# A graph layer on one core: the nodes' first layer norm moved from the edge indexing into the first layer's projection

### Which function is being tuned?

```python
# N, E, H, D, C, L = (2500, 40000, 8, 64, 512, 2)
def _layernorm(x, axis=-1, eps=1e-05):
    m = jnp.mean(x, axis=axis, keepdims=True)
    v = jnp.var(x, axis=axis, keepdims=True)
    return (x - m) / jnp.sqrt(v + eps)

xn = _layernorm(x, axis=-1)
x = x + gnn(xn, edge_index, ...) + mix(xn[None], ...)[0]
x = x + ffn(_layernorm(x, axis=-1)[None], ...)[0]
...
# in gnn:
enc = x
for l in range(L):
    q = (x @ Wq[l] + bq[l]).reshape(N, H, D)
    k = (x @ Wk[l] + bk[l]).reshape(N, H, D)
    v = (x @ Wv[l] + bv[l]).reshape(N, H, D)
    a = (q[dst] * k[src]).sum(-1) * scale
    ...                                     # softmax over the edges of each destination: alpha
    agg = jax.ops.segment_sum(alpha[:, :, None] * v[src], dst, num_segments=N).reshape(N, C)
    x = agg + (x @ Ws[l] + bs[l]) + enc
```

### Which lines change?

The buffer of 20 tiles, its loads, its stores and the five normalisations leave the indexing stage. Layer 0 gets a projection function of its own. It loads each raw tile into one of three buffers, normalises it there with one-tile statistics on VectorE and a square root on ScalarE, and stores it as `xn`. TensorE transposes it from the same buffer, and GpSimd adds the bias for the base from it. All its programs are written out over the 20 tiles, without a loop on the chip. VectorE normalises the first two tiles ahead of the weights and tile i+2 at the end of turn i.

```diff
-def index_edges(nc, a, T, ordered, xn_dram):
+def index_edges(nc, a, T, ordered):
...
-        x = m.sb("x", [P, NT, C])
-        ln = LayerNorm(nc, m, GN)
-        x_in = [m.sem(f"x_in{g}") for g in range(GROUPS)]
-        padded, normed, stored = (m.sem(n) for n in ("padded", "normed", "stored"))
...
-                def rows_of(dram, g, n):
-                    return dram[g * NODES:g * NODES + n * P, :].rearrange("(t p) c -> p t c", p=P)
-
-                for g in range(GROUPS):
-                    n = GN if g < GROUPS - 1 else GN - 1
-                    sp.dma_start(x[:, g * GN:g * GN + n, :], rows_of(a["x"], g, n)).then_inc(x_in[g], 16)
-                sp.wait_ge(padded, 1)
-                sp.dma_start(x[0:LAST, NT - 1, :], a["x"][(NT - 1) * P:N, :]).then_inc(x_in[GROUPS - 1], 16)
-                for g in range(GROUPS):
-                    sp.wait_ge(normed, (g + 1) * GN)
-                    sp.dma_start(rows_of(xn_dram, g, GN), x[:, g * GN:(g + 1) * GN, :]).then_inc(stored, 16)
-                sp.wait_ge(stored, 16 * GROUPS)
-
-            @block.scalar
-            def _(act):
-                for g in range(GROUPS):
-                    ln.root(act, g)
-
             @block.vector
-                def normalise(g):
-                    vec.wait_ge(x_in[g], 16 if g < GROUPS - 1 else 32)
-                    ln.stats(vec, lambda n: x[:, g * GN + n, :], g)
-                    ln.scale(vec, g)
-                    for n in range(GN):
-                        at = x[:, g * GN + n, :]
-                        ln.apply(vec, n, at, at).then_inc(normed, 1)
...
                 vec.nop().then_inc(counted, 1)
-                normalise(0)
                 vec.wait_ge(summed, 1)
...
                 vec.nop().then_inc(picked, 1)
-                normalise(1)
-                normalise(2)
                 vec.wait_ge(placed, 2)
...
                 vec.nop().then_inc(spread_done, 1)
-                normalise(3)
...
                 vec.nop().then_inc(ends_done, 1)
-                normalise(4)
...
+def normalise_project(nc, a, T, xn_dram, k_dram, v_dram, base_dram):
+    with ExitStack() as stack:
+        layer, XB = 0, 3
+        m = Memory(nc, stack, f"proj{layer}")
+        names = ("s", "k", "v", "q")
+        RAW = 4
+        S_, K_, V_, Q_ = range(4)
+        raw = m.sb("raw", [P, RAW, C])
+        w = m.sb("w", [P, 2, 4 * KC, C], F32R)
+        bias = m.sb("bias", [P, 4, C])
+        x = m.sb("x", [P, XB, C])
+        ln = LayerNorm(nc, m, 1)
+        enc = m.sb("enc", [P, 2, C])
+        xT = m.sb("xT", [P, 2, 2, KC, P], F32R)
+        out = m.sb("out", [P, 2, 3, C])
+        psT = [m.ps(f"psT{i}", [P, KC * P]) for i in range(2)]
+        psP = [m.ps(f"psP{i}", [P, C]) for i in range(4)]
+        w_in = [m.sem(f"w_in{i}") for i in range(RAW)]
+        bias_in = m.sem("bias_in")
+        w_highs, w_lows, xT_high = (m.sem(s) for s in ("w_highs", "w_lows", "xT_high"))
+        x_in = [m.sem(f"x_in{b}") for b in range(XB)]
+        xn_out = [m.sem(f"xn_out{b}") for b in range(XB)]
+        padded, normed = m.sem("padded"), m.sem("normed")
+        kv_out = [m.sem(f"kv_out{b}") for b in range(2)]
+        base_out = [m.sem(f"base_out{b}") for b in range(2)]
+        turned, xT_ready, projected, ready, split, biased = (
+            m.sem(s) for s in ("turned", "xT_ready", "projected", "ready", "split", "biased"))
+        qp = T["q_parts"]
+        with nc.Block() as block:
+            @block.sync
+            def _(sp):
+                def load(i):
+                    if i < NT - 1:
+                        sp.dma_start(x[:, i % XB, :], a["x"][i * P:(i + 1) * P, :]).then_inc(x_in[i % XB], 16)
+                    else:
+                        sp.wait_ge(padded, 1)
+                        sp.dma_start(x[0:LAST, i % XB, :], a["x"][i * P:N, :]).then_inc(x_in[i % XB], 16)
+                def store(i):
+                    sp.wait_ge(normed, i + 1)
+                    sp.dma_start(xn_dram[i * P:(i + 1) * P, :], x[:, i % XB, :]).then_inc(xn_out[i % XB], 16)
+                for i in range(XB):
+                    load(i)
+                for j, n in enumerate(names):
+                    for k in range(KC):
+                        i = j * KC + k
+                        if i >= RAW:
+                            sp.wait_ge(w_lows, i + 1 - RAW)
+                        sp.dma_start(raw[:, i % RAW, :], a[f"L0_gnn_W{n}"][layer, k * P:(k + 1) * P, :]
+                                     ).then_inc(w_in[i % RAW], 16)
+                    sp.dma_start(bias[:, j], a[f"L0_gnn_b{n}"][layer, :].partition_broadcast(P)).then_inc(bias_in, 16)
+                store(0)
+                store(1)
+                for i in range(NT):
+                    sp.wait_ge(ready, i * 4 + S_ + 1)
+                    sp.dma_start(base_dram[i * P:(i + 1) * P, :], enc[:, i % 2, :]).then_inc(base_out[i % 2], 16)
+                    if i + 2 < NT:
+                        store(i + 2)
+                    if i + XB < NT:
+                        sp.wait_ge(turned, i + 1)
+                        sp.wait_ge(biased, i + 1)
+                        sp.wait_ge(xn_out[i % XB], i // XB * 16 + 16)
+                        load(i + XB)
+                for b in range(2):
+                    sp.wait_ge(base_out[b], 16 * (NT // 2))
+                for b in range(XB):
+                    sp.wait_ge(xn_out[b], 16 * len(range(b, NT, XB)))
+            @block.tensor
+            def _(pe):
+                def flip(i):
+                    pe.wait_ge(normed, i + 1)
+                    for k in range(KC):
+                        last = pe.transpose(psT[i % 2][:, k * P:(k + 1) * P], x[:, i % XB, k * P:(k + 1) * P], T["ident"][:])
+                    last.then_inc(turned, 1)
+                flip(0)
+                for i in range(NT):
+                    if i + 1 < NT:
+                        flip(i + 1)
+                    pe.wait_ge(xT_ready, i + 1)
+                    for j in range(4):
+                        if i:
+                            pe.wait_ge(ready, i * 4 + j - 3)
+                        else:
+                            pe.wait_ge(w_lows, (j + 1) * KC)
+                        for k in range(KC):
+                            last = product(pe, psP[j][:], [xT[:, i % 2, h, k, :] for h in range(2)],
+                                           [w[:, h, j * KC + k, :] for h in range(2)],
+                                           start=(k == 0), stop=(k == KC - 1))
+                        last.then_inc(projected, 1)
+            @block.scalar
+            def _(act):
+                def high(i):
+                    act.wait_ge(turned, i + 1)
+                    act.copy(xT[:, i % 2, 0].rearrange("p k n -> p (k n)"), psT[i % 2][:]).then_inc(xT_high, 1)
+                ln.root(act, 0)
+                ln.root(act, 1)
+                for i in range(4 * KC):
+                    act.wait_ge(w_in[i % RAW], i // RAW * 16 + 16)
+                    act.copy(w[:, 0, i, :], raw[:, i % RAW, :]).then_inc(w_highs, 1)
+                    if i == KC - 1:
+                        high(0)
+                for i in range(NT):
+                    if i + 1 < NT:
+                        high(i + 1)
+                    for j, dram in ((K_, k_dram), (V_, v_dram)):
+                        act.wait_ge(ready, i * 4 + j + 1)
+                        act.dma_start(dram[i * P:(i + 1) * P, :], out[:, i % 2, j - 1, :]).then_inc(kv_out[i % 2], 16)
+                    if i + 2 < NT:
+                        ln.root(act, i + 2)
+                for b in range(2):
+                    act.wait_ge(kv_out[b], 32 * (NT // 2))
+            @block.vector
+            def _(vec):
+                def normalise(i):
+                    vec.wait_ge(x_in[i % XB], i // XB * 16 + 16)
+                    if i:
+                        vec.wait_ge(normed, i)
+                    ln.stats(vec, lambda n: x[:, i % XB, :], i)
+                    ln.scale(vec, i)
+                    ln.apply(vec, 0, x[:, i % XB, :], x[:, i % XB, :]).then_inc(normed, 1)
+                def low(i):
+                    vec.wait_ge(xT_high, i + 1)
+                    vec.tensor_tensor(xT[:, i % 2, 1].rearrange("p k n -> p (k n)"), psT[i % 2][:],
+                                      xT[:, i % 2, 0].rearrange("p k n -> p (k n)").bitcast(F32),
+                                      ALU.subtract).then_inc(xT_ready, 1)
+                normalise(0)
+                normalise(1)
+                for i in range(4 * KC):
+                    vec.wait_ge(w_highs, i + 1)
+                    vec.tensor_tensor(w[:, 1, i, :], raw[:, i % RAW, :], w[:, 0, i, :].bitcast(F32),
+                                      ALU.subtract).then_inc(w_lows, 1)
+                    if i == KC - 1:
+                        low(0)
+                vec.wait_ge(bias_in, 16 * 4)
+                for i in range(NT):
+                    b = i % 2
+                    if i + 1 < NT:
+                        low(i + 1)
```

(44 more changed lines are left out.)

### Where does the old version spend its time?

How to read it: one execution, slowest core, us unless ns; L and a number is a source line. 1 busy time by engine, 2 the same in 40 slices (tenths; PEclk the granted TensorE clock), 3 DMA queues, 4 the chain that set the end, 5 groups by cost and what they waited for, 6 DMA issues and landing times. The chain is left out here.

```text
span 3564.2 us, 54565 instructions
## 1 busy us (share of the span) xinstructions
PE 2593.2 (73%) x11106; PEld 1798.8 (50%) x11107; DVE 2445.8 (69%) x4728; ACT 1286.2 (36%) x6512; POOL 1731.0 (49%) x1645
## 2 busy tenths in 40 slices
PE   1899667647777669966666677770778896289998
PEld 1687223225555548823322455550665664267776
DVE  6555888887777755588888777778343545855555
ACT  0101888860000010078888000002333321554444
POOL 0012777746777601177775577774002532444444
PEclk8899999979999979999998899995898998689999
DMA  3433777746777653367776577772204222211010
GB/s 115 164 116 110 209 209 210 209 125 197 224 221 223 183 186 117 106 194 209 209 209 171 146 224 221 223 219 68 95 0 139 99 93 81 98 36 36 35 42 28
DMA packets 195462, 517.07 MB, mean 145 GB/s; under 512 B 29816, under 2 KB 30690, under 8 KB 195374
## 3 DMA queue, kind: packets, MB, share of 16 engines
q0 software_dynamic: 107520, 352.41, 34.4%
q1 hardware_dynamic: 76334, 142.71, 11.6%
q10 hardware_dynamic: 11520, 20.98, 1.6%
HBM read 453.19 MB, written 62.79 MB: 145 GB/s over the span
## 5 line engine op out<-in xcount | busy, mean ns | idle before, releaser
L1121 PE MATMUL agg_psA<-agg_wv,agg_hot 128*128 128x264 f32 (+1 forms) x2688 | 652.4, 393 | 194.7 <-DVE agg_hot L1071 134.1
L761 POOL DMA_INDIRECT agg_vbuf<-v_rows,edges_src x672 | 636.9, 948 | 298.6 <-issue 177.4
L761 POOL DMA_INDIRECT score_kbuf<-k_rows,edges_src x672 | 637.6, 949 | 257.8 <-issue 163.4
L865 PE MATMUL score_psQ<-layer_q_parts,score_hotT 128*128 x2016 | 529.4, 419 | 198.7 <-DVE score_prod L829 152.9
L1121 PEld LDWEIGHTS agg_psA<-agg_wv,agg_hot 128*128 128x128 f32 x2688 | 487.0, 190 | 360.4 <-issue 298.3
L885 ACT ACTIVATE score_prod<-score_prod 128x64 f32<-128x64 f32 x2688 | 644.2, 242 | 56.2 <-DVE score_prod L829 55.6
L1081 DVE TENSOR_TENSOR agg_wv<-agg_vbuf,agg_wt 128x512 f32<-128x512 f32 x672 | 460.5, 685 | 168.2 <-DMA agg_vbuf<-v_rows,edges_src 158.6
L885 ACT ACTIVATION_READ_ACCUMULATOR score_prod<-score_prod 128x1 f32 x2688 | 505.5, 188 | 0.0
L829 DVE TENSOR_TENSOR score_prod<-score_psQ,score_kbuf 128x512 f32<-128x512 f32 x672 | 438.6, 685 | 92.6 <-DMA score_kbuf<-k_rows,edges_src 75.6
L102 PE MATMUL proj_psP<-proj_w,proj_xT 128*128 128x512 f32 x1920 | 455.3, 397 | 17.2 <-DVE proj_xT L703 9.2
L865 PEld LDWEIGHTS score_psQ<-layer_q_parts,score_hotT 128*128 128x128 bf16 x2016 | 210.7, 105 | 455.8 <-issue 303.8
(11 more groups left out here) (274 smaller groups left out, 3208.8 us busy)
## 6 DMA issues: line engine op xcount, KB each, us to landing
score_kbuf<-k_rows,edges_src POOLq DMA_INDIRECT x672, 3.7
agg_vbuf<-v_rows,edges_src POOLq DMA_INDIRECT x672, 3.7
proj_enc<-xn_rows SPq DMA_DIRECT2D x40, 256.0 KB, 3.3
base_rows<-proj_enc SPq DMA_DIRECT2D x40, 256.0 KB, 2.0
k_rows<-proj_out ACTq DMA_DIRECT2D x40, 256.0 KB, 2.1
v_rows<-proj_out ACTq DMA_DIRECT2D x40, 256.0 KB, 2.1
layer_x<-base_rows SPq DMA_DIRECT2D x40, 256.0 KB
xn_rows<-index_x SPq DMA_DIRECT2D x5, 1024.0 KB, 4.3
```

What stands on the lines that cost most here:

```text
L761: pool.indirect_dma_start(bufs[:, s % U, :], None, table, bass.IndirectOffsetOnAxis(ap=T["src"][:, s:s + 1], axis=0)).then_inc(landed[s % ...
L865: last = pe.matmul(psQ[i][:], hotT[:, j % 2, i, :], one(qp[:, k, bass.ds(d, 1), :]), start=(k == 0), stop=(k == 2))
L1121: last = pe.matmul(psA[:, bass.ds(d % 2, 1), e, 0:hi - lo].rearrange("p o w -> p (o w)"), hot[:, u, :], wv[:, u % R, lo:hi], start=False, ...
```

### What were the times without the change?

| | |
|---|---|
| median of 3 runs | 3567.28 us (3566.04 to 3569.86) |
| the profiled execution's own time, its span | 3565.89 us, 3564.2 us |
| mean granted TensorE clock | 0.907 |
| busy: TensorE, VectorE, ScalarE, GpSimd | 73%, 69%, 36%, 49% of the span |
| indexing stage, about | 14.5 to 92 us of the span |
| layer 0's projection, about | 93 to 347 us of the span |

### Faster or slower?

Slower: a run takes 3.6% more time than it did.

The changed kernel takes 3698.48 us (median of 8, 3696.02 to 3702.59) against 3568.01 us, a ratio of 1.0365 (95% interval 1.0354 to 1.0377): 130 us slower. The profiled executions span 3697.5 and 3564.2 us.

A forecast was written before the change was run, and what follows sets the result against it. It took TensorE to set layer 0's projection pace and VectorE's chain the indexing stage's end: 3567.3 - 21 (indexing) + 108 (waits) + 36 (clock) + 3 (start) = 3693 us. It predicted 3690 us, 8 in 10 between 3650 and 3712.

The forecast's parts named there:

- The indexing stage gives back 21 us: Indexing stage: five group normalisations, 27 us in all, removed; some 6 us ran under TensorE products; about 21 us off the path.
- TensorE stands still for 6.0 us a turn: Layer 0's projection: TensorE waits 3.8 + 2.2 = 6.0 us from the end of tile i-1, for flip(i+1) ahead of project(i).
- It happens for the transposes of tiles 2 to 19: Layer 0's projection: the wait comes at flips 2 to 19, 18 x 6.0 = 108 us.
- The clock adds 1.6 to 2.3 us a turn, 2.0 in the middle: Layer 0's projection: each TensorE pause also costs granted clock, 18 x 2.0 = 36 us; with full clock 3657 us, chance 0.2.
- The start costs about 3 us more: Projection start: the first tiles' normalisations and the square root's table load, ahead of the weights, add about 3 us.
- Writing out the programs changes nothing: Layer 0's projection: writing the loops out changes nothing on a TensorE without gaps.
- The rival, that the normalisation fits under the products: Layer 0's projection: no stall, only the 21 us show, 3546 us; chance of any faster result 0.04.
- the sum: Whole kernel: 3567.3 - 21 + 108 + 36 + 3 = 3693 us, given as a prediction of 3690 us.

### Why was the prediction right?

The main cause of the 130 us is an order. In layer 0's projection VectorE normalises tile i+1 as the last thing of turn i-1, behind the query split, and TensorE's program has that tile's transposes ahead of the products of tile i. So TensorE waits 18 times for 5.67 us, 102 us in all, and starts again at half clock each time. With the normalisation moved to the start of VectorE's turn (and its square root with it on ScalarE), and nothing else changed, the kernel took 3554.2 us, 0.4% less than before the change (ratio 0.9962, 0.9948 to 0.9976), and the waits were gone.

Step by step:

- *The indexing stage gives back 21 us: five normalisations of 5.5 us, less some 6 us that lay under TensorE's products.* The stage became 21.5 us shorter, and VectorE now waits 6.80 us for products in one place where two of the normalisations stood.
- *TensorE stands still for 6.0 us a turn: 3.8 us from the queries' eviction to the end of their split and 2.2 us of normalisation.* Measured 3.44 us (eviction 203.69 to statistics 207.13) and 2.19 us (to the transposes at 209.32). With the gap filled by thrown-away products, so that the clock held, a turn took 17.55 us against 11.36 before the change: 6.2 us, with 0.3 of it from the pace of the products, told below. So the wait costs about 5.9 us a turn.
- *It happens for the transposes of tiles 2 to 19.* The trace lists 18 waits. The Trainium skill, page "TensorE: Matmul & The Clock Gate", section "Step-by-step: what each phase is for", says that matmuls stay in program order and only weight loads are pulled ahead. The trace agrees: the next products' operand was whole at 211.78, and yet they started only behind the transposes of 229.31.
- *The clock adds 1.6 to 2.3 us a turn, 2.0 in the middle.* With the gap filled the clock stayed at 1.00 and the turn fell from 19.66 to 17.55 us: 2.1 us on average. Single turns took from 18.8 to 20.3 us, so one gap cost between 1.2 and 2.7 us, a wider range than the forecast's. After each of the 18 gaps the granted clock was 0.50 when work resumed, and it came back 2.7 to 6.0 us later. The same page of the Trainium skill, section "What's actually happening", gives 1.2 GHz as the clock of the idle state; the 0.50 granted here is that level.
- *The start costs about 3 us more.* From the first load to the eviction of tile 0's queries it was 4.1 us more in the profiled pair (33.8 us against 29.7), with the 1.28 us table load among them. But this is not settled: in the five other traces with the same start it took 29.4, 29.8, 30.6, 30.6 and 32.5 us, so on average the start cost about 1.6 us.
- *Writing out the programs changes nothing.* Done alone in the kernel before it gave a ratio of 0.9990 (0.9981 to 1.0000).
- *The rival, that the normalisation fits under the products,* fails for this order only. In the other order it does fit: that kernel took 10.6 us less than the kernel before beside it, where the rival had 21 us less (3546 us). About 6 of the 10 us between are the slower products, and most of the rest is the start, 32.5 us in that trace.

What the sum left out, at nothing and without a reason, is the pace of the products at full clock. Twelve of them took 2.80 us instead of 2.72, 0.3 us a tile and about 6 us over 20 tiles, because the five small normalisation tiles had been allocated in front of the transposed operand. Allocated behind it, they left 2.72 us, and the one execution timed took 3690.8 us; with only the transposed operand behind them it was 2.80 us again, and 3697.8 us. That missing term is about the 5.5 us between the forecast's sum of 3693 us and the measured 3698.5 us. The other 3 us come from rounding the sum down to 3690 us.

The account of the profiled pair: -21.5 (indexing) + 18 x 8.30 (turns) + 4.1 (start) + 0.3 (last tile) = +132 us, against 133.3 us between the two profiled spans and 130 us between the medians. That it closes to about 1 us is partly chance, since the start varies by 4 us between traces and the unchanged rest of the kernel by 9. Of the 8.30 us about 5.9 are the wait, 2.1 the clock and 0.3 the pace; the wait and the clock were told apart by the run with the filled gap, the pace by the spacing of the evictions.

### What carries over to other kernels?

When work moves into a pipelined stage, don't ask only whether its engine has room (VectorE was busy for 39% of the time here), but whose program stands behind it: a producer at the end of one engine's turn and its consumer at the head of another's serialise the two, whatever slack both have. Put the producer ahead of the work that waits for the consumer's results. For each TensorE gap add the price of the clock, here 2.1 us on average for a gap of 5.67 us.

### What did the runs show of the hardware?

44 bytes a partition of small tiles, allocated ahead of the transposed float32r operand that TensorE loads as weights, slowed twelve products from 2.72 to 2.80 us, 3%, at a granted clock of 1.00. The rows of weight loads do not show it (188 ns at the median either way), those of the products do: 394 ns at the median against 389. In one and the same kernel, products that read another operand as weights stayed at 389 ns. Why the place matters, and which places are good, no run tells.

The clock's price of one and the same gap of 5.67 us was not constant: the turns with it took 18.8 to 20.3 us, against 17.55 us with the gap filled.
